# Graph attention layer: four gathered rows per output row summed on VectorE, and the last pair of tiles as two units

### Which function is being tuned?

```python
h0 = relu(layernorm(x))
inp = h0 @ W
h = tanh(inp + b)
e = (h @ a)[:, 0]
valid = sum(h, axis=1) != 0
mask = (adj > 0) & valid[None, :]
scores = where(mask, e[None, :], -1e30)
w = where(mask, exp(scores - max(scores, axis=1)), 0)
att = w / max(sum(w, axis=1), 1e-30)
out = x + att @ inp
```

### What was edited?

The first four rows of each output row are no longer summed by TensorE. `add_rows` takes the place of `diagonals` on VectorE: it divides the weights by their sum and adds the four weighted rows to x, one fused multiply-add of 128 x 256 for each tile and row; `sum_rows` is gone from TensorE, `sum_places` starts the sum in PSUM, and `finish` adds the two parts. The last pair of tiles becomes two units of one tile (NU is 33, it was 32), the last halves are dealt out two to a step, and the last three units have their gathers' row numbers set inside `collect`. The last half is scanned as two quarters.

```diff
-    NU = T // 2
+    NU = T // 2 + 1
...
+    def ntiles_of(u):
+        return 2 if u < NU - 2 else 1
...
-    CLOSE = NU - 4
-    LAST_HALVES = {NU - 6: NH - 10, NU - 5: NH - 8, NU - 4: NH - 6, NU - 3: NH - 3}
+    CLOSE = NU - 5
+    AT_ONCE = NU - 3
+    LAST_HALVES = {NU - 7: NH - 10, NU - 6: NH - 8, NU - 5: NH - 6, NU - 4: NH - 4, NU - 3: NH - 2}
...
-            def sum_rows(u):
+            def sum_places(u):
                 if u >= 2:
                     pe.wait_ge(ot_ready, u - 1)
-                pe.wait_ge(diag_ready, u + 1)
-                for t in range(2):
-                    for s in range(L):
-                        nc.tensor.matmul(acc[u % 2][:, t, :], diag[:, t, s, :], slots[:, u % 3, t * L + s, 0:D],
-                                         start=(t == 0 and s == 0), stop=False)
...
-                if k % 2 == 1:
-                    collect(k // 2)
...
+                if k >= T - 2:
+                    collect(k, 1)
+                elif k % 2 == 1:
+                    collect(k - 1, 2)
...
+                if unit_of(a) >= AT_ONCE:
+                    set_rows(unit_of(a))
...
-            def diagonals(u):
+            def add_rows(u):
+                a, nt = first_tile(u), ntiles_of(u)
                 dve.wait_ge(w_ready, u + 1)
-                v.tensor_tensor(diag, ident[:, :].unsqueeze(1).unsqueeze(1).broadcast_to([P, 2, L, P]),
-                                wexp[:, :, 0:L].unsqueeze(3).broadcast_to([P, 2, L, P]), op=ALU.mult).then_inc(diag_ready, 1)
-                v.tensor_scalar(dmax[:, u % 2, :], den[:, :], 1e-30, None, op0=ALU.max)
+                v.tensor_scalar(dmax[:, 0:nt], den[:, 0:nt], 1e-30, None, op0=ALU.max)
+                v.drain()
+                v.reciprocal(rden[:, u % 2, 0:nt], dmax[:, 0:nt])
+                v.drain()
+                v.tensor_tensor(att[:, 0:nt, :], wexp[:, 0:nt, 0:L],
+                                rden[:, u % 2, 0:nt].unsqueeze(2).broadcast_to([P, nt, L]), op=ALU.mult)
+                v.drain()
+                for s in range(L):
+                    for t in range(nt):
+                        last = v.scalar_tensor_tensor(part[:, u % 2, t, :], in0=slots[:, u % 3, t * L + s, 0:D],
+                                                      scalar=att[:, t, s:s + 1],
+                                                      in1=xres[:, a + t, :] if s == 0 else part[:, u % 2, t, :],
+                                                      op0=ALU.mult, op1=ALU.add)
+                    if s < L - 1:
+                        v.drain()
+                last.then_inc(rows_added, 1)
```

More of the change, by code:

```diff
@@ L58, in gnn_layer, with first_tile, unit_of, gathers_of @@
     NQ = T // 4
+    def first_tile(u):
+        return min(2 * u, T + u - NU)
+    def ntiles_of(u):
+        return 2 if u < NU - 2 else 1
+    def unit_of(a):
+        return max(a // 2, a + NU - T)
+    def gathers_of(u):
+        return ntiles_of(u) * L + PG
     PRE = 4
@@ L74, in halves @@
             return EARLY * (s - 1) // (S_UNIT - 1)
-        if n < NU - 6:
-            return EARLY + (NH - 12 - EARLY) * n // (NU - 7)
+        if n < NU - 7:
+            return EARLY + (NH - 12 - EARLY) * n // (NU - 8)
         return LAST_HALVES.get(n, NH)
@@ L194, in gnn_layer @@
         wt = sb("wt", [P, PG], f32)
[L195 to L199, removed]
+        wts = sb("wts", [P, 4 * D + PG * 2 * P], f32)
+        part = wts[:, 0:4 * D].rearrange("p (u t d) -> p u t d", u=2, t=2)
+        wback = wts[:, 4 * D:].rearrange("p (g c) -> p g c", c=2 * P)
+        dmax = sb("dmax", [P, 2], f32)
+        rden = sb("rden", [P, 2, 2], f32)
+        att = sb("att", [P, 2, L], f32)
         ot = sb("ot", [P, 2, 2, D], f32)
@@ L294, in load_half @@
                 for q in range(2):
+                    landed = quarter_in if f == NH - 1 and q == 0 else adj_in[f % RING]
                     sp.dma_start(adj_sb[:, f % RING, q * QUARTER:(q + 1) * QUARTER],
-                                 adj_t[f // 2 // BATCH, f // 2 % BATCH, 2 * (f % 2) + q, :, :]).then_inc(adj_in[f % RING], 16)
+                                 adj_t[f // 2 // BATCH, f // 2 % BATCH, 2 * (f % 2) + q, :, :]).then_inc(landed, 16)
             load_x(0)
@@ L382, in constants @@
                                allow_small_or_imprecise_dtypes=True).then_inc(consts, 1)
-                nc.gpsimd.iota(lists[:, :, K + 1].rearrange("p (k t) -> p k t", t=2), pattern=[[0, NU], [P, 2]], base=1, channel_multiplier=1,
+                nc.gpsimd.iota(lists[:, 0:T - 2, K + 1].rearrange("p (k t) -> p k t", t=2), pattern=[[0, NU - 2], [P, 2]],
+                               base=1, channel_multiplier=1, allow_small_or_imprecise_dtypes=True).then_inc(consts, 1)
+                nc.gpsimd.iota(lists[:, T - 2:T, K + 1], pattern=[[0, 2]], base=1, channel_multiplier=1,
                                allow_small_or_imprecise_dtypes=True).then_inc(consts, 1)
@@ L413, in _ @@
                 if u >= 3:
+                    pool.wait_ge(rows_added, u - 2)
                     pool.wait_ge(acc_ready, u - 2)
-                for s in range(2 * L):
+                for s in range(ntiles_of(u) * L):
                     gather_one(u, s)
@@ L427, in scan @@
             def scan(f):
+                if f == NH - 1:
+                    scan_quarter(f, 0)
+                    scan_quarter(f, 1)
+                    return
                 act.wait_ge(adj_in[f % RING], 32 * (f // RING + 1))
@@ L433, in scan, with scan_quarter @@
                                      accum_out=halfdeg[:, f % 2, f // 2:f // 2 + 1]).then_inc(scanned, 1)
+            def scan_quarter(f, q):
+                if q == 0:
+                    act.wait_ge(quarter_in, 16)
+                    act.wait_ge(half_packed, f - MRING + 1)
+                else:
+                    act.wait_ge(adj_in[f % RING], 32 * (f // RING) + 16)
+                last = nc.scalar.activation(mask[:, f % MRING, :].rearrange("p (c o) -> p o c", o=2)[:, q, :],
+                                            adj_sb[:, f % RING, q * QUARTER:(q + 1) * QUARTER], ACT.Relu,
+                                            accum_out=halfdeg[:, 1, T - 1:T] if q == 0 else lastdeg[:, :])
+                if q == 1:
+                    last.then_inc(scanned, 1)
             def stage_z(m):
@@ L451, in weigh @@
                 act.wait_ge(nmax_ready, u + 1)
-                for t in range(2):
+                for t in range(ntiles_of(u)):
                     last = nc.scalar.activation(wexp[:, t, :], sc[:, t, :], ACT.Exp, bias=nmax[:, t:t + 1],
@@ L458, in store @@
                 act.wait_ge(ot_ready, u + 1)
[L459 removed]
+                k, t, nt = first_tile(u) // 2, first_tile(u) % 2, ntiles_of(u)
+                act.dma_start(out_p[k // (BATCH // 2), k % (BATCH // 2), :, t:t + nt, :], ot[:, u % 2, 0:nt, :])\
+                   .then_inc(ot_out[u % 2], 16)
             for s in range(S_UNIT):
@@ L539, in prefix @@
                 pe.wait_ge(over_ready, u + 1)
-                nc.tensor.matmul(end, upto[:, :], over[:, 2 * u:2 * u + 2], start=True, stop=False)
-                nc.tensor.matmul(end[:, 1:2], ones[:, :], over[:, 2 * u:2 * u + 1], start=False, stop=True)\
-                  .then_inc(end_ready, 1)
+                if u >= 1:
+                    pe.wait_ge(back_ready, u)
+                a, nt = first_tile(u), ntiles_of(u)
+                last = nc.tensor.matmul(end[:, 0:nt], upto[:, :], over[:, a:a + nt], start=True, stop=(nt == 1))
+                if nt == 2:
+                    last = nc.tensor.matmul(end[:, 1:2], ones[:, :], over[:, a:a + 1], start=False, stop=True)
+                last.then_inc(end_ready, 1)
             def look_up(u):
@@ L546, in look_up @@
                 for g in range(PG):
-                    for t in range(2):
+                    for t in range(ntiles_of(u)):
                         last = nc.tensor.matmul(found_at[:, g, :], band[:, u % 3, t, g * P:(g + 1) * P],
-                                                lists[:, 2 * u + t, L:], start=(t == 0), stop=(t == 1))
+                                                lists[:, first_tile(u) + t, L:], start=(t == 0), stop=(t == ntiles_of(u) - 1))
                 last.then_inc(found_at_ready, 1)
@@ L554, in scores_back @@
                 pe.wait_ge(which_e_ready, u + 1)
-                for t in range(2):
+                if u >= 1:
+                    pe.wait_ge(wback_ready, u)
+                for t in range(ntiles_of(u)):
                     for g in range(PG):
@@ L563, in weights_out, with count_losses @@
                 for g in range(PG):
-                    for t in range(2):
+                    for t in range(ntiles_of(u)):
                         last = nc.tensor.matmul(w_at[:, g, :], band[:, u % 3, t, g * P:(g + 1) * P], wexp[:, t, L:],
-                                                start=(t == 0), stop=(t == 1))
+                                                start=(t == 0), stop=(t == ntiles_of(u) - 1))
```

(130 more changed lines are left out.)

36 lines of the change are left out of this document (17 added, 19 removed).

### What did one profiled run look like?

One profiled execution on the slowest core, in us unless ns is written; L12 is line 12 of the kernel. 1 busy time (PEld: TensorE's weight loads), 2 busy tenths in 40 slices (PEclk: granted clock), 3 DMA queues, 4 the chain that ended last, 5 costly groups with the idle time before them and its releaser, 6 DMA issues.

```text
span 871.4 us, 10106 instructions
## 1 busy us (share of the span) xinstructions
PE 614.9 (71%) x2587; PEld 459.6 (53%) x2626; DVE 504.7 (58%) x2337; ACT 533.8 (61%) x545; POOL 416.8 (48%) x453
## 2 busy tenths in 40 slices
PE   2637667676358677787787787878777874998665
PEld 2424444444036555666555565655565653776554
DVE  3447867766536365656645674664566563854563
ACT  2658878898856566665656566575666656535500
POOL 6323343431067555654565655445655544545440
PEclk9877987988557788777887777877877776867767
DMA  9999999999999999999999999999999999977421
GB/s 349 427 426 426 426 426 426 425 425 427 426 416 409 411 416 414 412 413 413 401 403 413 403 402 402 389 405 398 394 404 408 404 408 380 364 310 263 144 53 36
DMA packets 61164, 328.89 MB, mean 377 GB/s; under 512 B 10935, under 2 KB 11925, under 8 KB 27312
## 3 DMA queue, kind: packets, MB, share of 16 engines
q1 hardware_dynamic: 38016, 276.84, 77.3%
q0 software_dynamic: 17920, 42.46, 13.5%
q10 hardware_dynamic: 5168, 8.92, 2.8%
HBM read 319.62 MB, written 16.84 MB: 386 GB/s over the span
## 4 chain that ended last, share of the span: by engine, by line
DMA 58%; issue 15%; PE 12%; ACT 5%; DVE 5%; SPq 2%; POOL 2%; DVEq 1%; ACTq 0%; POOLq 0%
DMA adj_sb<-in_adj_dram 53%; PE pT L575 5%; DMA table<-arena 4%; ACT mask L431 4%; PE packed L532 2%; PE pT L582 2%; SPq L295 1%; PE pz L565 1%; POOL rstd L344 1%; PE pz L548 1%; PE pz L557 1%; ACT arena L446 1%; POOL arena L353 1%; DVE vals L704 1%; DVE arena L693 1%
## 5 line engine op out<-in xcount | busy, mean ns | idle before, releaser
L431 ACT ACTIVATE mask<-adj_sb 128x4096 uint8<-128x4096 int32 x128 | 463.2, 3619 | 240.2 <-DMA adj_sb<-in_adj_dram 233.8
L406 POOL DMA_INDIRECT arena<-table,idx x320 | 333.2, 1041 | 280.0 <-DVE idx L753 112.1
L575 PE MATMUL pT<-arena,wts 128*128 128x256 f32 x512 | 189.6, 550 | 0.3 <-DVE wts L805 0.3
L532 PE MATMUL packed<-mask,shifts 128*128 128x512 f16 x512 | 143.8, 412 | 39.7 <-ACT mask L431 37.1
L575 PEld LDWEIGHTS pT<-arena,wts 128*128 128x128 f32 x512 | 146.6, 294 | 32.4 <-issue 0.4
L565 PE MATMUL pz<-wexp,band 128*128 128x12 f32 x256 | 58.0, 361 | 100.4 <-ACT wexp L453 100.4
L805 DVE TENSOR_TENSOR wts<-ident,wexp 128x1024 f32<-128x1024 f32 x32 | 39.3, 1229 | 131.3 <-ACT wexp L453 131.2
L565 PEld LDWEIGHTS pz<-wexp,band 128*128 128x128 f32 x256 | 55.0, 317 | 103.0 <-ACT wexp L453 103.0
L516 PE MATMUL pz<-arena 128*128 128x256 f32 x256 | 76.4, 451 | 29.9 <-DVE arena L679 20.3
L532 PEld LDWEIGHTS packed<-mask,shifts 128*128 128x128 bf16 x512 | 51.6, 106 | 84.4 <-ACT mask L431 28.7
L516 PEld LDWEIGHTS pz<-arena 128*128 128x128 f32 x256 | 55.3, 228 | 42.7 <-DVE arena L679 24.0
(11 more groups left out here) (99 smaller groups left out, 716.0 us busy)
## 6 DMA issues: line engine op xcount, KB each, us to landing
adj_sb<-in_adj_dram SPq DMA_DIRECT2D x256, 1024.0 KB, 15.6
table<-arena POOLq DMA_DIRECT2D x32, 258.0 KB, 6.4
xres<-in_x_dram SPq DMA_DIRECT2D x8, 1024.0 KB, 24.3
out_dram<-ot ACTq DMA_DIRECT2D x32, 256.0 KB, 8.3
arena<-table,idx POOLq DMA_INDIRECT x320, 6.3
arena<-in_L_gnn_W_dram ACTq DMA_DIRECT2D x1, 256.0 KB, 8.2
arena<-in_L_gnn_b_dram ACTq DMA_DIRECT2D x1, 128.0 KB, 11.3
arena<-in_L_gnn_a_dram ACTq DMA_DIRECT2D x1, 128.0 KB, 14.4
```

What stands on the lines that cost most here:

```text
L406: pool.indirect_dma_start(out=slots[:, u % 3, s, :], out_offset=None, in_=table[:, :], in_offset=bass.IndirectOffsetOnAxis(ap=idx[:, u % 2 ...
L431: nc.scalar.activation(mask[:, f % MRING, :].rearrange("p (c o) -> p o c", o=2), adj_sb[:, f % RING, :].rearrange("p (o c) -> p o c", o=2) ...
L532: last = nc.tensor.matmul(packed[k % RING][:, :], shifts[:, NJ * i + j, :], words[:, j * BW:(j + 1) * BW], start=False, stop=(i == 1 and j ...
L575: nc.tensor.matmul(acc[u % 2][:, t, :], diag[:, t, s, :], slots[:, u % 3, t * L + s, 0:D], start=(t == 0 and s == 0), stop=False)
```

### How long did it take before?

| | |
|---|---|
| median of 3 runs | 875.59 us |
| profiled execution: time, span | 873.15 us, 871.4 us |
| busy: PE, DVE, ACT, POOL | 614.9, 504.7, 533.8, 416.8 us |
| chain that ended last | DMA 58%, issue 15%, PE 12%, ACT 5%, DVE 5% |
| DMA share from 600 to 700 us, 760 to 800, 800 to 830, 830 to 872 | 1.01, 0.73, 0.53, 0.16 |
| mean granted TensorE clock | 0.779 of full speed |

### What did the forecast say?

The adj stream was taken to set the pace until about 740 us, then one chain through VectorE and TensorE in the closing steps. Added step +20, closing steps -5, shorter end -8: +7 us, so 882 us, range 867 to 891.

### Faster or slower?

Run time went up by 2.3%.

The changed kernel takes 894.88 us (median of 4 runs, 893.34 to 896.53) against 875.72 us before: 1.0229 times as long, with a 95% interval of 1.0198 to 1.0259. The forecast was 882 us, with 891 us as its upper end. The profiled execution has a span of 891.6 us, 20.2 us more than before.

What follows compares the result with a forecast made beforehand.

Steps and rivals of the forecast that it cites:

- the split's terms: At the close, splitting the last pair of tiles: +20 us for one more step in series, 8 us off the end.
- The step added: At the close, the last tile is found only after a further sum: some 15 + 5 = 20 us more.
- the shorter end: From the last lists to the end: 27 us estimated in place of 35.1, with one tile, fewer gathers, no row sum.
- 5 us counted as saved from step 28 to step 30: Closing steps 28 to 30: about 5 us saved; lists to next find should take 16 us in place of 18.1.
- First step that failed: Until about 740 us: VectorE's 3.3 us more per two-tile unit fits its slack, so the adj stream keeps its pace.
- Second step that failed: Closing steps: TensorE's row sum goes; of 3.6 us slack VectorE's added work eats about 2.5, leaving about 1 us per step.
- The rival, a faster kernel: Five closing sums each give back 3.6 us or more, some 15 us in all: about 870 us; chance of faster 0.27.

### Why the prediction missed

**Direction right, size wrong.** Forecast was a loss of 7 us; 19.2 us were measured. The loss has two causes. With the sum of the rows on VectorE alone the kernel took 887.35 us, 11.7 us more than before; with the last pair of tiles split alone it took 883.65 us, 8.0 us more; together that is 19.7 us. So the miss is the sum on VectorE: it was counted as a gain of about 1 us in each closing step and as free before them, and it cost 11.7 us. The direction came out right by the split's terms alone.

**The split: right in the main.** The step added was put at 20 us and the shorter end at 8 us. With the split alone the added step took 20.9 us, and the end behind the last lists 26.1 us in place of 35.1. Of the 5 us counted as saved from step 28 to step 30, 3.3 appear in that run as well, though TensorE still sums the rows there: they come from the closing steps as newly dealt out, not from the work taken off TensorE. In the whole change they are gone: from unit 28 to unit 31 it lost 0.5 us.

**First step that failed: VectorE's longer turn, about 3.3 us a unit, which "its slack in a step of some 20 us takes up".** The transfers were busy with a share of 1.01, and from this I took VectorE to be free. It wasn't: in the changed kernel the row numbers of unit 27 are set 7.9 us late, before the closing steps begin. With tiny operations of about 4 us a unit added on VectorE to the kernel before, and TensorE's work left as it was, half 116 of adj was scanned 8.4 us late and the kernel took 890.26 us. Wide multiply-adds of about the same length held the half up by 3.4 us, so it isn't the data that VectorE moves. In the changed kernel that half came 5.0 us late. With TensorE kept at work by products of constants, at a granted clock of 0.76 as before, it came no earlier (742.5 us against 741.4), so it isn't TensorE's clock either. Added time on VectorE delays the stream, then; by what path isn't shown. In the last step before the close VectorE itself is the pace, and its longer turn shows almost in full: from half 116 to the rows of unit 27 the time grew from 8.7 to 11.5 us, and VectorE stands idle there for no more than 0.4 us, before and after.

**Second step that failed: about 1 us saved in each closing step.** VectorE's part of the sum was right: its multiply-adds took 4.5 us with their small steps, and the products of the places started 12.7 us behind the end of the lists in step 30, against 13.5 before: 0.8 us won, near the 1 us forecast. But the change took away the work that kept TensorE's clock up. Ahead of these products TensorE now stands idle for 3.61 us, and they take 3.75 us in place of 1.73, at a granted clock of 0.50 in place of 1.00: the lower of the two levels, 1.2 GHz. With products of constants put into that gap they took 1.79 us at 0.99, and the kernel 889.04 us in place of 894.88. The Trainium skill (TensorE: Matmul & The Clock Gate, Part 1: The HAM clock gate) says that the throttled state is the default and activity releases it. The trace agrees: 0.50 behind the gap, 0.99 with the gap filled. With the VectorE sum alone, units 28 to 31 take 77.1 us against 75.6: 1.5 us lost where 3 were to be won.

**The rival, a faster kernel, fell too.** It had the multiply-adds hide in VectorE's waits, so that each of five closing sums gives back 3.6 us or more; by its own terms (20 - 15 - 8) that makes 873 us and not the 870 it names. In step 30 the products of the places started 0.8 us sooner, not 3.6, and ended 1.2 us later.

**What stays open:** why the stream runs at 395 GB/s in place of 401 while each scan waits only for its own data, and why wide and tiny work of the same length delay it by 3.4 and 8.4 us. Later gathers are a candidate, but no run changed their times alone. With the tiny work moved behind the weights of the places, so that their gathers are no longer held up, the half still came 8.1 us late. And GpSimd's waits for VectorE's row numbers and for TensorE, added up between 420 and 740 us, didn't grow with the change: 105 us before, 104 after.

### What carries over to other kernels?

A transfer share of 1 doesn't make the engines beside it free: add a few microseconds of work that nothing uses to one and see whether the stream moves, before work is shifted onto it. When work is taken off TensorE, count what the remaining products cost at the lower clock, and read it from the gap that opens ahead of them. A finer last unit shortens the end, but where the steps run in series it adds a whole step: here 20.9 us for an end that is 9.0 us shorter.

### What did the runs show of the hardware that was not expected?

Fifteen operations on 128x2 elements, each with a drain, kept VectorE for about 3.8 us in each of the 32 units and cost the kernel 16.5 us (890.26 against 873.77); seven multiply-adds on 128x256 elements, 3.9 us, cost it 12.4 us (886.18). For this kernel a microsecond of VectorE in small operations was no cheaper than one in wide operations. Most of the added work was hidden, and still more than 12 us showed, though VectorE was busy for only 58% of the span before.
